# W1 loaded as transfers of 124 and of 4 partitions instead of one of 128

## What was changed

W1's rows 0 to 123 and its rows 124 to 127 are loaded by two transfers from the same queue, one behind the other. Each raises the same semaphore by 16, so TensorE waits for 48 (b1 is the third 16) instead of 32.

```diff
                     sp.dma_start(slot(0)[:, 0, :], x_eights[0, :, 0, :]).then_inc(first_quad_in, 16)
-                    sp.dma_start(w1_sb[:], w1).then_inc(w1_in, 16)
+
+                    for rows in (slice(0, P - 4), slice(P - 4, P)):
+                        sp.dma_start(w1_sb[rows, :], w1[rows, :]).then_inc(w1_in, 16)
                     sp.dma_start(w2_sb[:], w2).then_inc(w2_in, 16)
                     sp.dma_start(slot(0)[:, 1, :], x_eights[0, :, 1, :]).then_inc(x_in[0], 16)
...
-            pe.wait_ge(w1_in, 32)
+            pe.wait_ge(w1_in, 48)
             nc.tensor.matmul(h2_ps, b1_sb[:], ones[:], start=True, stop=False)
```

## What the kernel has to compute

```python
h = gelu(cond @ W0 + b0)
h = gelu(h @ W1 + b1)                       # W1 is (128, 128)
att = softmax(h @ W2 + b2)                  # (128, 8)
agg_w = einsum('bk,koi->boi', att, weight)  # one 64x64 matrix per sample
agg_b = att @ bias_k
out = x + einsum('boi,bih->boh', agg_w, x) + agg_b[:, :, None]
```

## Baseline

| what | before |
|---|---|
| time, median of 3 runs | 164.65 us (164.34 to 164.76) |
| the profiled execution, its own time | 164.51 us |
| its span | 163.0 us |
| bytes moved by DMA, mean rate | 67.47 MB, 414 GB/s |
| share of 16 DMA engines' span, loads and stores | 49.7% and 49.2% |
| TensorE busy with matmuls | 122.1 us (75%) |
| VectorE, ScalarE, GpSimd busy | 95.8, 74.5, 81.0 us |

### Its profile

How to read it: one execution, slowest core, us unless ns; L and a number is a source line. 1 busy time by engine, 2 the same in 40 slices (tenths; PEclk the granted TensorE clock), 3 DMA queues, 4 the chain that set the end, 5 groups by cost and what they waited for, 6 DMA issues and landing times.

```text
span 163.0 us, 1603 instructions
## 1 busy us (share of the span) xinstructions
PE 122.1 (75%) x562; PEld 60.7 (37%) x562; DVE 95.8 (59%) x88; ACT 74.5 (46%) x70; POOL 81.0 (50%) x72
## 2 busy tenths in 40 slices
PE   0469405999999999999999999999999999000000
PEld 0346103445454545454545454545454544000000
DVE  2016992187767777677776677776777766600000
ACT  0350000267556676567665576755667655500000
POOL 1016205177667777667776677766777580000000
PEclk9999999999999999999999999999999999955555
DMA  5999999999999999999999999999999999999996
GB/s 167 385 392 424 424 428 422 420 418 422 430 430 424 428 432 422 422 434 424 426 424 430 424 428 434 422 426 434 420 428 432 424 424 430 430 426 426 434 424 255
DMA packets 9481, 67.47 MB, mean 414 GB/s; under 512 B 772, under 2 KB 1286, under 8 KB 1286
## 3 DMA queue, kind: packets, MB, share of 16 engines
q1 hardware_dynamic: 4656, 33.63, 49.7%
q10 hardware_dynamic: 4822, 33.82, 49.2%
HBM read 33.89 MB, written 33.55 MB: 414 GB/s over the span
## 4 chain that ended last, share of the span: by engine, by line
PE 73%; DVE 7%; DMA 3%; POOL 1%; ACT 1%; issue 1%; DVEq 0%; POOLq 0%
PE psum L352 69%; DMA cond_sb<-in_cond_dram 3%; DVE blocks L277 2%; DVE blocks L280 2%; DVE ring L293 2%; POOL staged_blocks L176 1%; PE psum L336 1%; ACT L211 1%; PE psum L322 1%; PE psum L304 0%; PE psum L310 0%; PE psum L306 0%; PE psum L308 0%; DVE blocks L286 0%; PE psum L317 0%
## 5 line engine op out<-in xcount | busy, mean ns | idle before, releaser
L352 PE MATMUL psum<-staged_x,staged_blocks 64*128 64x512 f32 x512 | 112.2, 597 | 8.5 <-POOL staged_blocks L176 8.3
L293 DVE TENSOR_SCALAR ring<-psum,bias_mixed 64x1024 f32<-64x1024 f32 x64 | 82.1, 1283 | 33.6 <-PE psum L352 33.1
L221 ACT ACTIVATE ring<-psum,bias_mixed 64x1024 f32<-64x1024 f32 x64 | 71.1, 1110 | 58.3 <-PE psum L352 57.9
L352 PEld LDWEIGHTS psum<-staged_x,staged_blocks 64*128 64x128 f32 x512 | 53.9, 189 | 66.7 <-issue 66.6
L171 POOL COPY staged_x<-ring 128x2048 f32<-128x2048 f32 x32 | 60.5, 1892 | 2.7 <-DVE att_blocks L261 1.7
L176 POOL TENSOR_TENSOR staged_blocks<-blocks,sample_mask 128x256 f32<-128x256 f32 x32 | 21.0, 657 | 39.5 <-PE psum L352 32.8
L160 POOL COPY bias_wide<-bias_sets 8x128 f32<-8x128 f32 x2 | 0.5, 284 | 9.8 <-DMA bias_sets<-in_L_cond_bias_k_dram 9.8
L300 PE MATMUL psum<-identity,cond_sb 128*128 128x128 f32 x1 | 0.5, 474 | 6.1 <-DMA cond_sb<-in_cond_dram 6.1
L336 PE MATMUL psum<-wsets,att_blocks 32*128 32x256 f32 x32 | 4.3, 664 | 0.0
L277 DVE STREAM_TRANSPOSE blocks<-psum 128x1024 f32<-128x1024 f32 x2 | 3.7, 1904 | 0.2 <-PE psum L336 0.2
L280 DVE STREAM_TRANSPOSE blocks<-psum 128x1024 f32<-128x1024 f32 x2 | 3.6, 1844 | 0.0
(11 more groups left out here) (31 smaller groups left out, 12.6 us busy)
## 6 DMA issues: line engine op xcount, KB each, us to landing
ring<-in_x_dram SPq DMA_DIRECT2D x15, 2048.0 KB, 31.1
out_dram<-ring ACTq DMA_DIRECT2D x15, 2048.0 KB, 26.4
ring<-in_x_dram SPq DMA_DIRECT2D x2, 1024.0 KB, 6.3
out_dram<-ring ACTq DMA_DIRECT2D x2, 1024.0 KB, 9.9
wsets<-in_L_cond_weight_dram ACTq DMA_DIRECT2D x1, 128.0 KB, 8.7
cond_sb<-in_cond_dram ACTq DMA_DIRECT2D x1, 64.0 KB, 5.4
w_sb<-in_L_cond_W_dram SPq DMA_DIRECT2D x1, 64.0 KB
w_sb<-in_L_cond_W_dram ACTq DMA_DIRECT2D x1, 64.0 KB
```

Source lines behind the costliest of these rows:

```text
L221: last = nc.scalar.activation(place(g, i, 1 - i), out_row(g, i, 1 - i), ACT.Identity, bias=bias_mixed[half(1 - i), 1, g:g + 1])
L293: last = nc.vector.tensor_scalar(place(g, i, i), out_row(g, i, i), bias_mixed[half(i), 0, g:g + 1], None, ALU.add)
L352: last = nc.tensor.matmul(psum[:, k * H + b * BANK:k * H + (b + 1) * BANK], staged_blocks[half(i), p, ri, :, :, :].rearrange("p e u q -> p ...
```

## Timing with the edit

About level: a run takes 0.27% more time than it did.

The changed kernel took 165.2 us (median of 20 runs, 164.68 to 165.71), the kernel before 164.67 us (20 runs, 164.34 to 165.11). The ratio is 1.0027, with a 95% interval of 1.0018 to 1.0036: 0.44 us slower, with 0.3 to 0.6 us in the interval (the medians by themselves lie 0.53 us apart). The profiled execution took 164.75 us, its span is 163.3 us (before: 164.51 and 163.0 us).

The account below looks back on a forecast made before the run. The prediction took data movement, and how evenly the DMA engines finish, to bound the kernel; up to 0.6 us later against nothing or -0.2 us, weighed 2 to 3, gave +0.1 us: 164.8 us, range 164.2 to 165.6 us.

Parts of the forecast that it names:

- a lean to slower: Whole kernel: chance 0.28 of slower by over 0.3%, against 0.2 of faster by over 0.3%; within 0.3% had 0.52.
- the case that came true: End of the stores: the four loaded engines are among the late ones, end up to 0.6 us later; weighed 2 to 3.
- The end is set by data movement, and a prologue a little late costs nothing.: Last 23 us: only the stores' queue works, so a prologue late by a few tenths of a us costs nothing by itself.
- The added issue puts the later loads back by 0.45 us without a gap that reaches the end.: SyncE queue: one more issue, later loads about 0.45 us later, covered by the 1 MB first half of x in flight.
- 124 rows go to four engines, which take 24 small packets more.: W1's load: four engines take 31 + 1 packets instead of 8, 0.6 us more; the other twelve have 0.2 us less.
- The price of 26 ns a packet: Small packets on a DMA engine: 26 ns each, from 318 mostly small packets in the first 7.5 us.
- The sum of +0.1 us.: Kernel's end: up to 0.6 us later against nothing or -0.2 us, weighed about 2 to 3, gives +0.1 us.
- Extra packets come out at the end as so many times 26 ns, less what the engine has in hand, wherever the engine gets them.: From W1's load to the stores' end: 24 x 26 ns = 0.6 us more on four engines moves the end up to 0.6 us.

## Review

### Why the prediction held, and where it was off

The prediction was 164.8 us with a range of 164.2 to 165.6 us, no difference within 0.3% as the likeliest case, and a lean to slower. Measured were 165.2 us, 0.27% above before (0.18 to 0.36%). The time lies in the range, but that it fell within 0.3% was narrow, and the case that came true was the one that had been thought the less likely.

The main cause of the outcome is that W1's rows went unevenly over the DMA engines, in the place ahead of the second half of the first x pair (a load of 1 MB). Loading 124 rows by one transfer and leaving the other four out, with no instruction added, took 165.09 us, 0.27% above before, just as the change did; splitting W1 into 112 and 16 rows, which adds the instruction and keeps all engines even, took 164.75 us, 0.03% above.

- *The end is set by data movement, and a prologue a little late costs nothing.* Right. With W1 whole but issued behind that second half, the matmul that uses it came 2.1 us later (10.9 against 8.76 us), and the time was 164.84 us against 164.71, a difference within its interval, and 0.3 us at most.
- *The added issue puts the later loads back by 0.45 us without a gap that reaches the end.* The size was too large: both issues for W1 took 0.71 us together where one had taken 0.42, and the second half of the first x pair was issued 0.23 us later. The conclusion was right: with 112 + 16 rows it was issued 0.55 us later than before, and the time stayed.
- *124 rows go to four engines, which take 24 small packets more.* Right: with the 124 rows alone the loads' queue had 16 packets fewer than before, which is 4 rows less and 4 landing writes in place of 16, and with the change 4.3 engines were still at work from 162.0 to 162.5 us where there had been 1.3. The price of 26 ns a packet agrees with the some 20 GB/s at which W1's last rows came over one engine when it was split into 127 and 1 rows, and with 25 ns a packet when 127 rows were loaded once more at 100 us.
- *The sum of +0.1 us.* This is the term that was mis-sized: the change measured +0.44 us. I gave 2 chances in 5 to the four engines being among the last, worth up to 0.6 us, and 3 in 5 to nothing or a gain of 0.2 us. Some four engines were indeed the last in the trace (which ones, it doesn't tell); that their lateness is what made the time longer is not shown, and the next point speaks against it.
- *Extra packets come out at the end as so many times 26 ns, less what the engine has in hand, wherever the engine gets them.* The prediction's reckoning rests on this, and it fell in part. With the same 124 + 4 rows behind the second half, the engines ended as unevenly (14 packets from 162 to 164 us against 4 with W1 whole), yet the time was the same, 164.85 against 164.84 us. 124 rows loaded once more at 100 us cost no more than 128 rows did. 122 + 6 rows, 54 packets more on two engines, cost 0.5 us where 54 x 26 ns would be 1.4 us. Only 127 rows on one engine, loaded once more at 100 us, made one engine plainly the last, and of their 3.2 us of work 1.3 us reached the end.

What stays open: how the place turns the same uneven load into 0.44 us or nothing. The changed kernel had moved 0.08 MB less than before by 8 us (266 against 276 GB/s), worth 0.19 us, less than half of the cost, which fits engines that have nothing queued behind W1 while four work through it; but by 15 us the kernel with the uneven load behind the second half lacked nearly as much and lost nothing. Against the kernel before, the intervals of the two places (1.0018 to 1.0036 and 1.0 to 1.0017) lie close together, so part of the difference may be noise. Nor was it shown how much each engine has in hand before it is the last.

### What to carry to other kernels

Where a kernel fills the DMA engines from start to end, the number of rows of even a small transfer matters more than the number of transfers: 112 + 16 rows cost nothing that shows, 124 rows cost 0.44 us of 165. Keep rows a multiple of 16, and look first at the packet count of a queue: missing landing writes (4640 against 4656 with 124 rows alone, of which 4 are rows) show that a transfer ran on fewer engines. If a load must be uneven, try it later in the queue: behind 2 MB of `x` instead of 1 MB the same rows cost 0.01 us, give or take 0.2.

### What the runs showed of the hardware

- Behind a transfer of 127 rows of 512 bytes, which took 0.32 us to issue on SyncE, the issue of the next one, a single row, took 4.08 us; behind 124 and behind 122 rows both issues together took 0.71 us. The next large load was issued at 6.08 instead of 2.34 us, and the kernel took 1.6 us more than before.
- The landing writes followed the rows in every kernel. For W1 they were 32 with 112 + 16 rows, 4 with 124, 8 with 124 + 4 and with 122 + 6, 2 with 127 + 1, against 16 with one transfer of 128 rows (4672, 4640, 4648, 4648 and 4642 packets on the loads' queue against 4656).
- A packet of 512 bytes took some 26 ns where hardly another engine was at work, and 25 ns in turn with packets of 8 KB. 127 of them on one engine made the kernel longer by 1.3 us, which is 10 ns each.
